# Attention in periods of four steps, with context and sums in one tile shape

## The edit

The loop goes by four steps (p), in two halves. The first half holds scores of two steps, then all of the period's fill; the second holds scores of two steps, then context of the four steps before and their sums. Context is computed as four tiles of 32 columns, the shape of the sums, with twice as many matmuls. The weights of the query and output projections and the query bias are laid out by head pairs on the host, so that the queries of a projected tile are one pair and leave PSUM in one copy of 128 partitions instead of two of 64. Only the first query projection tile stands ahead of attention; before it was two.

```diff
-            for hh in range(2):
-                pj, base = _pair_of_head(2 * qmi(k) + hh)
-                dve_q[k] = v_op(
-                    "tensor_scalar_add", QT(k // 4, pj % 4)[base:base + 64, :],
-                    ps[hh * 64:(hh + 1) * 64, :],
-                    bq2b[hh * 64:(hh + 1) * 64, qmi(k):qmi(k) + 1], inc=(hh == 1))
+            dve_q[k] = v_op(
+                "tensor_scalar_add", QT(k // 4, k % 4), ps,
+                bq2b[:, qmi(k):qmi(k) + 1], inc=True)
...
             for k2 in range(2):
                 for hh in range(2):
                     c = hh * 512 + k2 * 256
-                    mm(CT_BANK[64 * hh:64 * hh + 64, 0:256],
-                       V128(2 * st + k2)[:, (2 * j2 + hh) * P:
-                                         (2 * j2 + hh) * P + 64],
-                       PT(n)[:, c:c + 256],
-
-                       start=(st == 0 and k2 == 0),
-                       stop=(st == 7 and k2 == 1), skip=True)
+                    for e in range(2):
+                        r, col = 64 * hh + 32 * e, (2 * j2 + hh) * P + 32 * e
+                        mm(CT_BANK[r:r + 32, 0:256],
+                           V128(2 * st + k2)[:, col:col + 32],
+                           PT(n)[:, c:c + 256],
+                           start=(st == 0 and k2 == 0),
+                           stop=(st == 7 and k2 == 1), skip=True)
...
-        for k in range(258):
-            for n in (2 * k, 2 * k + 1):
-                if n < 512:
-                    scores(n)
-            if k == 0:
-                q_first(2)
-                q_first(3)
...
-            for n in ctx_steps(k):
-                context(n)
-            for n in ctx_steps(k):
-                if n % 4 == 3:
-
-                    for m in range(n - 3, n + 1):
-                        sums(m)
-                if n % 8 == 7:
-                    todo += [(n // 8, p) for p in range(3)]
-            if k in count:
...
+        for p in range(129):
+            for half_ in range(2):
+                k = 2 * p + half_
+                if p < 128:
+                    scores(2 * k)
+                    scores(2 * k + 1)
+                if k == 0:
+                    q_first(1)
+                    q_first(2)
+                if k == 1:
+                    q_first(3)
...
+                if half_ == 0 and p in count:
+                    i_, c_ = count[p]
...
+                    for _ in range(c_):
+                        next(run[i_])
+                if half_ == 1 and p:
+                    group = range(4 * p - 4, 4 * p)
+                    for n in group:
+                        context(n)
+                    for n in group:
+                        sums(n)
+                    if p % 2 == 0:
+                        todo += [(p // 2 - 1, part) for part in range(3)]
+                if todo:
+                    divide(*todo.pop(0))
```

More of the change, by code:

```diff
@@ L27 @@
 ARENA_BYTES = 203 * KB
[L30 to L34, removed]
 def _heads_of_pair(pj):
@@ L398, in kev @@
                              AF.Identity, bias=bk2b[:, m:m + 1], inc=True)
-        QLOC = [0, 2, 1, 3]
         wd_wq, pe_q, dve_q = {}, {}, {}
         def qmi(k):
-            return 4 * ((k // 4) % 4) + QLOC[k % 4]
+            return k % 16
         def ld_wq(k):
@@ L469, in q_first @@
             t_wait(*wd_wq[k])
-            ps = half(PS_C if k < 2 else PS_D, k)
+            ps = half(PS_C if k == 0 else PS_D, k)
+            if k == 3:
+                t_wait(DVE, dve_q[1])
             for c in range(16):
@@ L477, in build_program @@
         q_first(0)
-        q_first(1)
         pe_0, act_0, dve_0 = C['pe'], C['act'], C['dve']
@@ L504, in scores @@
             if n == 0:
-                t_wait(DVE, max(dve_0, dve_q[1]))
+                t_wait(DVE, max(dve_0, dve_q[0]))
                 t_wait(ACT, act_0)
             t_wait(ACT, act_e.get(n - 3, 0))
-            if st == 0 and qq == 0 and i % 2 == 0:
-                t_wait(DVE, dve_q[4 * grp + 1 + i])
+            if st == 0 and qq == 0:
+                t_wait(DVE, dve_q[4 * grp + i])
             for k2 in range(2):
@@ L530, in context @@
             if st == 0:
-                t_wait(DVE, dve_ct[u - 1] if u else dve_q[3])
+                t_wait(DVE, dve_ct[u - 1] if u else dve_q[2])
             for k2 in range(2):
@@ L574, in divide @@
             hh = part - 1
-            h = _heads_of_pair(pj)[hh]
             if hh == 0:
@@ L578, in divide @@
             for r in (0, 32):
-                b = (h % 2) * 64 + r
+                b = 64 * hh + r
                 dve_nm[u] = v_op(
                     "tensor_mul",
-                    CTXT(qh, h // 2)[b:b + 32, qq * 256:qq * 256 + 256],
+                    CTXT(qh, pj)[b:b + 32, qq * 256:qq * 256 + 256],
                     CTU(u)[64 * hh + r:64 * hh + r + 32, 0:256],
@@ L724, in build_program @@
         for i_ in range(20):
-            a_, b_ = 4 + i_ * 124 // 20, 4 + (i_ + 1) * 124 // 20
-            share[i_] = list(range(a_, b_))
+            share[i_] = list(range(1 + i_ * 63 // 20, 1 + (i_ + 1) * 63 // 20))
         for i_ in range(24):
[L728 to L739, removed]
-        count = {}
[L742 to L753, removed]
+            share[20 + i_] = list(range(64 + i_ * 64 // 24, 64 + (i_ + 1) * 64 // 24))
+        count = {}
+        for i_, ps_ in share.items():
+            for j_, p_ in enumerate(ps_):
+                count[p_] = (i_, 16 * (j_ + 1) // len(ps_) - 16 * j_ // len(ps_))
         g_wait(PE, pe_0)
@@ L758, in build_program @@
         todo = []
-        for k in range(258):
-            for n in (2 * k, 2 * k + 1):
-                if n < 512:
-                    scores(n)
-            if k == 0:
-                q_first(2)
-                q_first(3)
[L766 to L770, removed]
-            for n in ctx_steps(k):
-                context(n)
-            for n in ctx_steps(k):
-                if n % 4 == 3:
-                    for m in range(n - 3, n + 1):
-                        sums(m)
-                if n % 8 == 7:
-                    todo += [(n // 8, p) for p in range(3)]
-            if k in count:
[L781 to L791, removed]
+        for p in range(129):
[9 more added lines that the diff above has]
+                    q_first(3)
+                if k < 128 and k % 8 == 5:
+                    join_bo(k // 8)
+                if k == 128:
+                    for w in range(4):
+                        ld_xc(w)
+                if half_ == 0 and p in count:
+                    i_, c_ = count[p]
+                    if i_ not in run:
+                        kind, t = FILL[i_]
+                        if kind == "Q":
+                            assert 4 * p + 2 >= 64 * (t // 4 - 2)
+                        run[i_] = q_tile(t) if kind == "Q" else w_tile(t)
+                    for _ in range(c_):
[10 more added lines that the diff above has]
+                    divide(*todo.pop(0))
@@ L892, in wo_mm @@
                 if tm == 4 and h == 0:
-                    t_wait(DVE, dve_nm[63 if dc in (13, 15) else 61])
+                    t_wait(DVE, dve_nm[63 if dc == 15 else 61])
                 for n in range(2):
@@ L899, in wo_mm @@
             pe_wo[(tm, h)] = C['pe']
-        DC4 = [d for d in range(16) if d not in (13, 15)]
+        DC4 = range(15)
         def wo_tile(tm, h=0):
@@ L910, in wo_tile @@
                 wo_mm(4, 1, DC4)
-                wo_mm(4, 0, (13, 15))
-                wo_mm(4, 1, (13, 15))
+                wo_mm(4, 0, (15,))
+                wo_mm(4, 1, (15,))
                 return
@@ L1774, in make_in_maps @@
     ds = np.asarray(inputs["L0_ffn_down_scale"], np.float32)
+    rows = np.concatenate([np.arange(64 * h, 64 * h + 64) for pj in range(16)
+                           for h in _heads_of_pair(pj)])
     shared = dict(
-        wq=asc(np.asarray(inputs["L0_attn_Wq"], np.float32)
+        wq=asc(np.asarray(inputs["L0_attn_Wq"], np.float32)[:, rows]
                .reshape(16, P, 16, P).transpose(2, 1, 0, 3)
@@ L1783, in make_in_maps @@
                .reshape(16, P, 2, 256).transpose(2, 1, 0, 3).reshape(2, P, 4096)),
-        wo=asc(np.asarray(inputs["L0_attn_Wo"], np.float32)
+        wo=asc(np.asarray(inputs["L0_attn_Wo"], np.float32)[rows]
                .reshape(16, P, 4, 512).transpose(2, 1, 0, 3).reshape(4, P, II)),
-        bq2=asc(bq.reshape(16, P).T),
+        bq2=asc(bq[rows].reshape(16, P).T),
         bk2=asc(bk.reshape(4, P).T),
```

## What the kernel has to compute

```python
x = x + attn(layernorm(x))        # x: (4, 2048, 2048) float32
x = x + ffn(layernorm(x))         # silu(h @ Wg) * (h @ Wu) @ Wd, 8192 wide, int weights with scales

def attn(x):                      # 32 query heads, 8 key/value heads, 64 wide
    q = (x @ Wq + bq).reshape(B, S, 32, 64).transpose(0, 2, 1, 3)
    k = (x @ Wk + bk).reshape(B, S, 8, 64).transpose(0, 2, 1, 3)   # then repeated 4 times
    v = (x @ Wv + bv).reshape(B, S, 8, 64).transpose(0, 2, 1, 3)   # then repeated 4 times
    scores = einsum('bhqd,bhkd->bhqk', q, k) / sqrt(64)
    ctx = einsum('bhqk,bhkd->bhqd', softmax(scores), v)
    return ctx.transpose(0, 2, 1, 3).reshape(B, S, 2048) @ Wo + bo
```

## The kernel as it stood

| what | before |
|---|---|
| time, median of the runs | 1991.2 us (lowest 1989.4) |
| profiled execution: slowest core's time, which is the span | 1991.5 us (other cores from 1987.2) |
| TensorE matmul busy | 1918.2 us, 96% |
| VectorE busy | 1268.1 us, 64% |
| ScalarE busy | 1099.3 us, 55% |
| chain that ended last, by engine | PE 90%, DVE 4%, DMA 4%, issue 2% |

### One profiled run, no edit

The page is one execution under the profiler, slowest core; times in us unless marked ns, Lnnn a source line. Parts: engine busy times, 40 slices in busy tenths (PEclk is TensorE's granted clock), DMA queues, the critical chain, the costliest instruction groups (busy, mean ns, idle before and its releaser), DMA issues.

```text
span 1991.5 us, 38380 instructions; the slowest of 8 cores (1987.2 to 1991.5 us)
## 1 busy us (share of the span) xinstructions
PE 1918.2 (96%) x13456; PEld 897.9 (45%) x13456; DVE 1268.1 (64%) x2081; ACT 1099.3 (55%) x1243; POOL 170.4 (9%) x265
## 2 busy tenths in 40 slices
PE   5999899999999999999999999999999999999998
PEld 3544444444444445444444444444444444444443
DVE  5623566666666667666666666666666565778677
ACT  2425798988888873544444444444444362526250
POOL 2001111110001100000100000000001000001010
PEclk8999999999999999999999999999999999999999
DMA  9527633342135427888888877777778698578967
GB/s 243 188 43 126 114 70 73 73 80 55 44 65 92 112 76 223 154 158 152 149 148 153 142 131 131 139 129 128 127 130 135 136 298 237 186 224 252 280 206 222
DMA packets 83176, 290.16 MB, mean 146 GB/s; under 512 B 11056, under 2 KB 11056, under 8 KB 69040
## 3 DMA queue, kind: packets, MB, share of 16 engines
q0 software_dynamic: 22080, 148.91, 44.7%
q1 hardware_dynamic: 60912, 138.81, 21.5%
HBM read 394.64 MB, written 60.82 MB: 229 GB/s over the span
## 4 chain that ended last, share of the span: by engine, by line
PE 90%; DVE 4%; DMA 4%; issue 2%; ACT 0%; DVEq 0%; ACTq 0%; SPq 0%; POOLq 0%
PE PS_B L172 23%; PE PS_D L172 21%; PE PS_C L172 19%; PE PS_A L172 18%; DVE arena L206 3%; PE PS_C L168 3%; PE PS_A L168 3%; PE PS_B L168 2%; DMA arena<-wq 2%; PE PS_D L183 1%; DMA arena<-wv 1%; PE PS_D L168 1%; DVE arena L208 1%; DMA arena<-xt 0%; DMA arena<-dws 0%
## 5 line engine op out<-in xcount | busy, mean ns | idle before, releaser
L206 DVE TENSOR_TENSOR arena<-arena 128x1024 bf16<-128x1024 bf16 (+4 forms) x1192 | 621.6, 551 | 140.9 <-ACT arena L193 78.6
L172 PE MATMUL PS_B<-arena 128*128 128x512 bf16 (+1 forms) x2461 | 540.9, 358 | 2.7 <-DVE arena L206 2.3
L172 PE MATMUL PS_D<-arena 128*64 128x256 bf16 (+2 forms) x4646 | 510.4, 302 | 31.2 <-DVE arena L206 26.2
L193 ACT ACTIVATE arena<-arena 128x1024 bf16<-128x1024 bf16 x416 | 416.3, 1049 | 205.9 <-PE PS_C L168 95.3
L172 PE MATMUL PS_C<-arena 128*128 128x512 bf16 (+1 forms) x2131 | 465.0, 354 | 3.5 <-DVE arena L206 2.6
L172 PE MATMUL PS_A<-arena 128*128 128x512 bf16 (+2 forms) x2009 | 432.3, 354 | 10.0 <-DMA arena<-wv 6.5
L193 ACT ACTIVATE arena<-PS_B 128x1024 bf16<-128x1024 f32 (+1 forms) x203 | 194.0, 955 | 267.9 <-PE PS_B L168 265.1
L172 PEld LDWEIGHTS PS_B<-arena 128*128 128x128 bf16 (+1 forms) x2461 | 216.6, 97 | 273.7 <-issue 45.8
L172 PEld LDWEIGHTS PS_D<-arena 128*64 128x64 bf16 (+2 forms) x4646 | 221.3, 102 | 239.8 <-issue 171.8
L172 PEld LDWEIGHTS PS_C<-arena 128*128 128x128 bf16 (+1 forms) x2131 | 183.8, 97 | 233.8 <-issue 43.2
L172 PEld LDWEIGHTS PS_A<-arena 128*128 128x128 bf16 (+1 forms) x2009 | 173.2, 98 | 223.4 <-issue 53.3
(11 more groups left out here) (48 smaller groups left out, 945.7 us busy)
## 6 DMA issues: line engine op xcount, KB each, us to landing
arena<-dws SPq DMA_DIRECT2D x288, 256.0 KB, 6.1
arena<-gwt POOLq DMA_DIRECT2D x32, 1024.0 KB, 10.7
arena<-uwt POOLq DMA_DIRECT2D x32, 1024.0 KB, 10.3
dws<-dwt POOLq DMA_DIRECT2D x64, 512.0 KB, 12.7
arena<-xt SPq DMA_DIRECT2D x16, 1024.0 KB, 12.0
arena<-wq POOLq DMA_DIRECT2D x32, 512.0 KB, 6.5
arena<-wo POOLq DMA_DIRECT2D x6, 2048.0 KB, 23.5
arena<-xt SPq DMA_DIRECT2D x32, 256.0 KB, 5.3
```

The costliest lines, as they stand in the source:

```text
L172: e.matmul(o, ll, rr, start=a, stop=b, skip_group_check=k))
L193: e.activation(o, i, f, bias=b, scale=s)
L206: getattr(e, n)(*a).then_inc(DVE, 1))
```

## Expected

TensorE was taken to set attention's pace, with ScalarE's 3.68 us per period as a cap. Four steps fall from 4.40 to 3.75 to 3.9 us; 128 periods at 0.5 us save about 64: 1991 - 64 = 1927 us, range 1906 to 1954.

## On the chip

The edit saved 1.5% of the run time.

The changed kernel takes 1961.6 to 1962.9 us against 1989.4 to 1991.8 us: the ratio is 0.985 (95% interval 0.9831 to 0.987), a gain of 30 us where 64 were forecast.

A forecast was written before the change was run, and what follows sets the result against it.

The forecast's parts named there:

- The saving per period: In attention, four steps fall from 4.40 us to 3.75 to 3.9; 0.5 us over 128 periods saves about 64 us.
- seven changes of the array's shape: TensorE's 4.04 us attention period fits seven, about 0.09 us each; four stay, so about 0.3 us goes.
- the wait for VectorE: TensorE waits for VectorE's copy at each new fill tile; most of it goes, 0.15 to 0.3 us per period.
- Context in narrow tiles streams the same passes: In attention, context in four narrow tiles takes the same TensorE passes as in two wide ones.
- strongest way to lose: 48 narrow matmuls cannot issue at four per 0.11 us; context at twice its passes costs 113 us, ending near 2040.
- ScalarE's floor: In attention, exps 0.92 us apart allow four steps in 3.68 us on ScalarE alone, which caps further gain.

## Review

### Why the prediction was wrong

The forecast was 1927 us, in a range of 1906 to 1954; the kernel takes 1962 and gains half of the 64 us.

The main cause: the steady gain came as forecast, and two costs that the sum had no term for took 46 us on the slowest core. One is a single wait of 21.2 us for query weights at the start of attention; with the lower clock behind it, its period (four steps of attention) is 26.6 us instead of 3.70, 23 us lost. The other is nine stops of TensorE for late instruction packets, 14.3 us of idle time and 23 us lost with the half clock that followed four of them. Without both, 1960 - 23 - 23 = 1914 us is left.

That is 13 us under the forecast. Attention's first exp starts 4.9 us earlier, as one query tile fewer stands ahead of it, and the kernel before had a smaller loss of the first kind, a period of 10.75 us instead of 4.26; the forecast had no term for either. The account on the slowest core: 66 us from the shorter periods (127 x 0.52), 5 from the earlier start, less 23 - 6.5 for the longer wait for query weights and 23 for the stops, gives 31 us.

**The saving per period: right.** The forecast took seven changes of the array's shape per period down to four, at 0.09 us each, and took the wait for VectorE away, for 3.75 to 3.9 us per period in place of 4.40. The trace after has 3.70 us with five fill matmuls, 3.91 with six and 4.34 with eight, and no wait for VectorE at a later fill tile. Measured by the exps' starts, attention's 127 periods averaged 4.46 us before, 4.41 without the 6.5 us of its own wait; after they average 4.25, and 3.89 without the two losses ((127 x 4.25 - 46) / 127): 0.52 us saved, where 0.5 was forecast. The Trainium skill, "TensorEngine Tiling (Array Packing)", section Key Properties, says that a change of the tiling mode drains TensorE. The traces agree in that a change costs time: putting context back into two wide tiles, one more change per period, took the period from 3.70 to 3.82 us.

**"Context in narrow tiles streams the same passes": right for the passes, incomplete for the kernel.** This step failed: the forecast counted passes of the array and put nothing for the doubled number of context instructions. It did name the narrow matmuls as its strongest way to lose, but by their pace of issue. Their pace held: all 48 ran at four per 0.11 us. What did not hold was the supply behind them. Twice as many context instructions use up a 16 KB packet in about 7 us (8.8 with context in wide tiles, 9.4 in the kernel before), and where the DMA engines were full of weights and activations, packets came 7.7 to 11.5 us apart at the stops, and TensorE went on 1.1 to 1.5 us after each such packet had landed. Two runs show that it takes both. With context in wide tiles and the same loads, the stops on the same core fell from 14.3 to 3.2 us (1957 us). With narrow tiles and a sixteenth of the later weights loaded, they fell to 2.2 us on the slowest core (1944 us). So in the kernel as changed, the narrow tiles lost more in stops than the 0.12 us per period that they saved.

**No term for the start: wrong.** This step failed too. The change moves a query tile from ahead of attention into it, and the forecast put that at nothing. The end of that tile also triggers the load of the next query weights. Moved, this load was issued behind two 2 MB loads of output weights in GpSimd's queue and landed 40.6 us later, and TensorE waited 21.2 us for it. With those two loads put behind the query weights the wait was gone altogether.

**The two costs are not independent.** With the output weights loaded later alone the kernel took 1952 us, not the 1938 to 1944 expected: as TensorE no longer stood still for data, the same loads made it stop for instructions, 25.9 us in all on the slowest core. With later loads and wide context it took 1938 us, 19 us less than with wide context alone. With later loads, narrow tiles and a sixteenth of the later weights it took 1931 and 1933 us; 12 us of the 1931 were lost in five periods around stops at the start, which leaves 1919 us, 8 under the forecast.

**ScalarE's floor: nearly right.** It was put at 3.68 us per period from starts 0.92 us apart. Where little fill ran the period was 3.61 us, with exps 0.90 us apart: the floor is 0.07 us lower than put, and no period went below it. In most periods, 3.70 us and more, TensorE and not ScalarE set the pace.

What stays open: which DMA engine's queue holds an instruction packet up, and why. The records show that packets come late under load, not behind what. The Trainium skill, "DMA: Bandwidth & Descriptors", section Queues, rings and completion order, says that each DMA engine takes turns between its queues a whole packet at a time; no run here tests that.

### What to carry to other kernels

When a change splits matmuls, count instructions per microsecond as well as passes: the same array time in twice the instructions needs its code sooner, and under heavy loads it may come late. Here the form with fewer, wider matmuls was the better one, 1957 against 1962 us and, with the output weights loaded later, 1938 against 1952 (on two chips), though each of its periods was 0.12 us longer. When a change moves a piece of work, follow the loads that its end triggers, and what stands ahead of them in the queue. And a wait that is removed under full DMA engines may come back as another; price it with the load still there.

### What the runs showed of the hardware

- TensorE's instructions arrive in 16 KB packets, 256 instructions each by the count of added instructions and added packets. With packets some 7 us apart it stopped nine times between 160 and 705 us under the kernel's loads, 14.3 us in all; with 8.8 us (300 us / 34, wide context, the slowest core's packets) twice on the same core. With 7 us again, but lighter loads (DMA share 0.21 instead of 0.37 between 400 and 700 us), the stops were 2.2 us in all on the slowest core.
- The profile calls such a stop "issue": a gap on TensorE for which no semaphore, engine or data transfer is named, mostly 0.8 to 3.8 us long. Its sign is a packet in the instruction queue that starts late against its neighbours and lands 1.1 to 1.5 us before TensorE goes on, at all eight stops of 0.8 us or more in the changed kernel.
- A stop of 2 us was followed by a granted clock of 0.72 over 5 us, 1.2 GHz for part of them; four of the nine stops were followed by such a drop, for 3.4 us each. The nine stops lost 23 us in all, with 14.3 us idle.
